# Four rotated heads in place of eight in a relative-attention and mixture-of-experts block

## The chip, the cores and the metric

One Trainium2 chip with eight cores. The kernel runs on all eight at once, each core on its own sequence of 512 positions; the cores don't talk to each other. The metric is the device time of the slowest core in microseconds. A core has five engines with an instruction queue each, worked off in order: PE (matrix products), DVE (VectorE), ACT (ScalarE), POOL (GpSimd) and SP (which only issues transfers here). They are held together by semaphores that the kernel raises and waits on by hand.

## What is computed

For x of shape (8, 512, 128), with 16 heads of 8 channels and 8 experts of which each token uses two:

```python
xn = _layernorm(x)
x  = x + attn(xn, ...) + ffn(xn, W13, W2, Wr)

# attn: layer norm again (gamma, beta), then
q, k, val = xn @ Wq + bq, xn @ Wk + bk, xn @ Wv + bv        # 16 heads of 8
p    = sinusoidal(512, 128) @ Wpos                          # positions, per head
AC   = einsum('bihd,bjhd->bhij', q + u, k)                  # content scores
BD   = relative_shift(einsum('bihd,jhd->bhij', q + v, p))   # position scores, shifted
out  = softmax((AC + BD) / sqrt(128)) @ val                 # then @ Wf + bf

# ffn: cw = the two largest router weights of each token, normalised
for e in range(8):
    x1, x3 = split(xf @ W13[e])                             # 344 hidden channels
    out += cw[:, e] * ((silu(x1) * x3) @ W2[e])
```

`relative_shift` puts a column of zeros before the 512 x 512 scores, reads the 512 x 513 numbers again as 513 rows of 512 and drops the first row: each row of scores is moved by another amount, and what falls out of a row's end comes from the next row.

## The kernel before, in words

A **unit** is one head's 128 rows of scores (a tile of 128 x 512); 16 heads of T = 4 tiles make UNITS = 64 units. All engines go through a loop of 66 steps, one unit per step, in a software pipeline that is written out by hand: in step s PE issues the content scores of unit s + 1 into the one bank `ac_ps` (`content_scores`, L647), DVE adds the position scores of unit s and finds the row's minimum of the negated sum (`add_scores`, L949), ACT takes the exponential (`softmax_exp`, L494), PE transposes unit s - 2 (`transposes`, L676), ACT and DVE copy the transposed tile out as a high and a low half-precision part (`evac_high` L499, `evac_low` L956), and PE multiplies unit s - 4 with the values (`weighted_v`, L689). The next unit's content scores wait until DVE has read `ac_ps`.

The position scores come in two ways. For a **written head** PE multiplies q + v with p (`position_scores`, L602), ACT copies each tile to the ring `bdw` (`evac_scores`, L483, at the steps of `evac_at`), SP writes the head to DRAM (`write_scores`, L263) and reads it back one word shifted into the ring `bdr` (`read_scores`, L270). The read is issued only after the write has landed; both rings have three places. For a **turned head** nothing leaves the chip: the shift of a sum of sines and cosines is a rotation of the query side. Per head PE forms two products (`angles`, L623), DVE multiplies them with cosines and sines (`turn_products`, L871 and L872), POOL adds them (`turn_sum`, L367), ACT rounds the sum (`turn_high`, L489) and POOL takes the rest (`turn_low`, L371). Then PE multiplies it with fixed encodings: the diagonal blocks in 24 matmuls (`diagonals`, L632 and L635), which DVE masks into `placed` (`place_diagonals`, L880 and L883), and everything off the diagonal in six matmuls per unit (three in the last tile) straight on top of the content scores (`turned_scores`, L661).

Heads 0 to NT - 1 are turned, the others are written; NT = 8. Heads go in groups of four (`GH`) for q, k and p, each group projected at once (`project_q` L588, `project_k` L592, `project_p` L585) and split by ACT and DVE (`hold_high`, `make_slot`). p is only projected for groups with written heads. In the loop's order two turned heads and two written ones alternate, eight units each.

The experts' work hangs on the same steps. `JOB_AT` gives the steps at which PE issues the 24 gate/linear jobs (three to an expert, six matmuls each, L708), with tanh on ACT (L505), the products on DVE (L987, L995) and the split into high and low on POOL (`split_hidden`). `DOWN_AT` gives the steps of the 16 half down projections (18 matmuls, L720), which ACT scales with the router's weights (`scale_expert`, L475) and POOL adds (`add_expert`). Projections and down halves share the bank `y_ps`, so each waits for what stood there to be copied out. `W13_AT` and `W2_AT` are the steps at which POOL splits the next expert's weights; SP's queue loads experts 3 to 7 between the writes and reads, each after the split that frees its staging buffer.

Of the kernel before, what the change touches and what calls it, by code (L numbers as in the profile page):

```python
# [13 lines left out]
P = 128  # L14
# [7 lines left out]
def build(nc, x, W13, W2, wproj, colsd, rowsd, wf, wpos_t, table, masks, order, trig, encoded, out):  # L22
# [22 lines left out]
    NT = 2 * GH  # L45
# [11 lines left out]
    order_of_heads = [h for n in range(NG) for h in (2 * n, 2 * n + 1, NT + 2 * n, NT + 2 * n + 1)]  # L57
# [3 lines left out]
    ORDER = {"p": (2, 3), "q": (0, 2, 3, 1), "k": (0, 2, 1, 3)}  # L61
    Q_AT, K_AT, P_AT = {6: 3, 14: 1}, {4: 2, 16: 1, 22: 3}, {8: 3}
# [15 lines left out]
    W13_AT = {2: 1, 9: 2, 18: 3, 22: 4, 29: 5, 35: 6, 43: 7}  # L78
    W2_AT = {5: 0, 13: 1, 20: 2, 26: 3, 32: 4, 38: 5, 45: 6, 53: 7}

    evac_at = {0: 2, 1: 3}
    for d, first in enumerate((2, 6, 12, 20, 27, 34, 42), start=1):
        for t in range(T):
            evac_at[first + t] = T * d + t

    with ExitStack() as ctx:
# [91 lines left out]
        p_ps = {2: y_ps, 3: y_ps}  # L178
        q_ps = (tp_ps[0], y_ps, tp_ps[1], y_ps)
# [69 lines left out]
        def _(sp):  # L249
# [56 lines left out]
            write_scores(7)  # L306
            read_scores(7)
# [7 lines left out]
        def _(pool):  # L315
# [76 lines left out]
            def norm_heads(n, last=False):  # L392
# [6 lines left out]
                for i, dst in enumerate((heads0,) if last else (heads0, heads)):  # L399
                    u = slice(i * 2 * T, (i + 1) * 2 * T)  # L400
                    pool.tensor_tensor(dst[:, :, 2 * n:2 * n + 2, :].rearrange("p t g d -> p g t d"),
                                       tmp[:, u, :].rearrange("p (g t) d -> p g t d", t=T),
                                       rs[:, u].rearrange("p (g t) -> p g t", t=T).unsqueeze(3).broadcast_to([P, 2, T, HD]),
                                       ALU.mult).then_inc(s["heads_made"], 1)
# [765 lines left out]
```

## Time and profile before

| | before |
|---|---|
| median of 3 runs | 221.4 us (221.35 to 222.24) |
| span of the profiled execution, slowest core | 220.2 us |
| spans of the eight cores | 210.9 to 220.2 us |
| busy on that core | PE 183.8, DVE 156.3, ACT 140.1, POOL 125.4 us |
| chain that ended last, by engine | PE 56%, DVE 16%, issue 10%, ACT 8%, POOL 6%, DMA 3% |
| moved by DMA | 24.03 MB |

Matmul ends are modelled and matmuls overlap in the records, so PE's busy time overstates its work; starts of instructions are the better measure. A step's length is read from one start of the score addition (L949) to the next. The clock is TensorE's, as a share of 2.4 GHz: a stretch is granted either all or half of it. "Idle before" is an engine's idle time just ahead of an instruction with what ended it.

### The profile page before, as it was taken

How to read it: one execution, taken by the hardware profiler on the slowest of the kernel's cores; microseconds unless marked ns; L12 is line 12 of the kernel's file. 1: busy time of each engine (PE TensorE's matmuls, PEld its weight loads, DVE VectorE, ACT ScalarE, POOL GpSimd, SP SyncE). 2: the span in 40 equal slices, each digit the busy share in tenths (PEclk: the TensorE clock that was granted, in tenths of full speed). 3: DMA queues.
4: the chain of work that ended last, by engine and by line, in shares of the span. 5: the costliest groups of instructions: out<-in, count | busy, mean ns of one | idle time of the engine just before them, and what ended most of it. 6: DMA issues, size and time to landing. Idle time of an engine off the chain costs nothing.

```text
span 220.2 us, 4945 instructions; the slowest of 8 cores (210.9 to 220.2 us)
## 1 busy us (share of the span) xinstructions
PE 183.8 (84%) x1716; PEld 124.0 (56%) x1716; DVE 156.3 (71%) x338; ACT 140.1 (64%) x264; POOL 125.4 (57%) x165
## 2 busy tenths in 40 slices
PE   0296999883869995999899988989979999998864
PEld 0142446452248754667547647657567676766653
DVE  0627966886894866687697695876877978779752
ACT  2566444585372886268858776686777875678852
POOL 8373038434253557059798498596985983365210
PEclk9999559998585996799969999999999999999997
DMA  6983016392387543500444345304500450000001
GB/s 134 261 213 124 0 72 124 89 289 42 156 160 130 191 152 139 191 1 3 120 170 191 100 191 193 96 1 194 191 3 0 195 192 3 0 4 0 3 0 48
DMA packets 8175, 24.03 MB, mean 109 GB/s; under 512 B 1176, under 2 KB 4184, under 8 KB 6104
## 3 DMA queue, kind: packets, MB, share of 16 engines
q1 hardware_dynamic: 7864, 23.45, 34.7%
q8 instruction: 14, 0.23, 0.5%
q10 hardware_dynamic: 288, 0.28, 0.5%
q14 instruction: 9, 0.07, 0.2%
HBM read 15.06 MB, written 8.67 MB: 108 GB/s over the span
## 4 chain that ended last, share of the span: by engine, by line
PE 56%; DVE 16%; issue 10%; ACT 8%; POOL 6%; DMA 3%; DVEq 0%; ACTq 0%; POOLq 0%
PE bank L708 11%; PE bank L676 7%; PE bank L661 7%; PE bank L647 6%; PE bank L720 6%; PE bank L632 3%; DVE PTl L956 3%; PE bank L635 3%; PE bank L689 3%; DVE hb L987 3%; DMA acc<-x 3%; ACT hb L505 2%; PE bank L592 2%; PE bank L588 2%; DVE bdr L949 2%
## 5 line engine op out<-in xcount | busy, mean ns | idle before, releaser
L494 ACT ACTIVATE bdr<-bdr,nmax 128x512 f32<-128x512 f32 x64 | 46.2, 723 | 23.3 <-DVE nmax L949 23.0
L956 DVE TENSOR_TENSOR PTl<-bank,PTh 128x512 f16<-128x512 f32 x64 | 43.5, 682 | 3.6 <-ACT PTh L499 3.5
L676 PE MATMUL bank<-tab,bdr 128*128 128x128 f32 x256 | 40.1, 281 | 3.2 <-DVE PTl L956 2.7
L499 ACT ACTIVATE PTh<-bank 128x512 f16<-128x512 f32 x64 | 37.5, 589 | 8.1 <-PE bank L676 7.9
L708 PE MATMUL bank<-xnT,w 128*128 128x512 f16 (+1 forms) x144 | 38.7, 409 | 1.5 <-DVE placed L883 1.2
L676 PEld LDWEIGHTS bank<-tab,bdr 128*128 128x128 f32 x256 | 29.8, 145 | 15.2 <-issue 10.1
L647 PE MATMUL bank<-slot_k,slot_qu 32*128 32x512 f16 x64 | 25.9, 405 | 12.1 <-DVE nmax L949 10.3
L386 POOL TENSOR_SCALAR hh<-hb 128x512 f16<-128x512 f32 (+1 forms) x24 | 14.8, 618 | 29.8 <-DVE hb L995 29.0
L389 POOL TENSOR_TENSOR hl<-hb,hh 128x512 f16<-128x512 f32 (+1 forms) x24 | 27.8, 1158 | 2.0
L949 DVE CUSTOM_DVE_ANT_0 bdr<-bank,placed 128x512 f32<-128x512 f32 x32 | 22.0, 688 | 8.3 <-PE bank L661 8.0
L987 DVE SCALAR_TENSOR_TENSOR hb<-hb,bank 128x512 f32<-128x512 f32 (+1 forms) x24 | 16.5, 685 | 14.4 <-ACT hb L505 14.4
L505 ACT ACTIVATE hb<-bank 128x512 f32<-128x512 f32 (+1 forms) x24 | 14.3, 597 | 19.0 <-PE bank L708 18.5
L708 PEld LDWEIGHTS bank<-xnT,w 128*128 128x128 f16 (+1 forms) x144 | 14.8, 110 | 19.8 <-issue 10.4
L949 DVE CUSTOM_DVE_ANT_0 bdr<-bank,bdr 128x512 f32<-128x512 f32 x32 | 21.9, 684 | 3.9 <-PE bank L647 3.5
L661 PE MATMUL bank<-enc,turned_q 128*128 128x383 f16 (+5 forms) x144 | 22.7, 289 | 0.4 <-DVE turned_q L1018 0.4
L689 PE MATMUL bank<-vv,PTh 128*128 128x17 f16 x256 | 20.8, 171 | 1.2 <-DVE PTl L956 1.1
L483 ACT ACTIVATE bdw<-bank 128x512 f32<-128x512 f32 x32 | 19.1, 599 | 2.9 <-PE bank L602 2.9
L689 PE MATMUL bank<-vv,PTl 128*128 128x17 f16 x256 | 20.5, 170 | 0.0
L689 PEld LDWEIGHTS bank<-vv,PTh 128*128 128x128 f16 x256 | 18.7, 96 | 1.6 <-issue 1.0
L720 PE MATMUL bank<-w,hh 128*128 128x128 f16 (+1 forms) x192 | 18.8, 225 | 0.0
L720 PE MATMUL bank<-w,hl 128*128 128x128 f16 (+1 forms) x96 | 17.8, 224 | 0.0
L367 POOL TENSOR_TENSOR xn<-xn 128x512 f32<-128x512 f32 x7 | 8.9, 1269 | 15.0 <-DVE xn L872 15.0
(131 smaller groups left out, 338.4 us busy)
## 6 DMA issues: line engine op xcount, KB each, us to landing
scratch<-bdw SPq DMA_DIRECT2D x8, 1026.0 KB, 6.6
bdr<-scratch SPq DMA_DIRECT2D x8, 1024.0 KB, 4.9
wstage<-W SPq DMA_DIRECT2D x8, 344.0 KB
w2stage<-W SPq DMA_DIRECT2D x8, 128.0 KB
trig_sb<-trig SPq DMA_DIRECT2D x1, 640.0 KB, 9.3
enc<-encoded SPq DMA_DIRECT2D x1, 513.0 KB, 10.2
w2stage<-W SPq DMA_DIRECT2D x8, 44.0 KB
tab<-table SPq DMA_DIRECT2D x1, 320.0 KB, 6.9
```

What stands on the lines that cost most here:

```text
L389: pool.tensor_tensor(hl[0:w, e % 2, f, :], hb[0:w, j % HB, :], hh[0:w, e % 2, f, :], ALU.subtract).then_inc(s["hidden_lo"], 1)
L494: act.activation(e, e, ACT.Exp, bias=nmax[:, k % GU:k % GU + 1], scale=-1.0).then_inc(s["exp_done"], 1)
L499: act.activation(PTh[:, k % PTR, :], turned_bank(k)[:, :], ACT.Copy).then_inc(s["hi_made"], 1)
L647: mm = pe.matmul(ac_ps[:, :], slot["qu"][r, n, t * P:(t + 1) * P], slot["k"][r, n, :], start=True, stop=not turned(k))
L661: mm = pe.matmul(dst, q, e, start=False, stop=(m == len(below + above) - 1))
L676: mm = pe.transpose(turned_bank(k)[:, c * P:(c + 1) * P], scores_of(k)[:, c * P:(c + 1) * P], idf)
L689: mm = pe.matmul(pv_ps[:, i * VC:(i + 1) * VC], pt[:, k % PTR, c * P:(c + 1) * P], vv[:, c, h, 0:VC], start=(m == 0), stop=(m == len(parts ...
L708: mm = pe.matmul(dst[0:w, :], w13[:, wp, e % WR, o + P * f:o + P * f + w], xnT[:, xp, :], start=(m == 0), stop=(m == len(TERMS) - 1))
L720: mm = pe.matmul(y, (hl if hp else hh)[0:w, e % 2, f, t * P:(t + 1) * P], w2[0:w, wp, e % WR, f, :], start=(m == 0), stop=(m == len(parts) ...
L949: V.tensor_tensor_reduce(out=scores_of(k), in0=ac_ps[:, :], in1=moved, scale=-SCALE, scalar=3.0e38, op0=ALU.add, op1=ALU.min, accum_out=nm ...
L956: V.tensor_tensor(PTl[:, k % PTR, :], turned_bank(k)[:, :], PTh[:, k % PTR, :], ALU.subtract).then_inc(s["lo_made"], 1)
L987: V.scalar_tensor_tensor(out=h, in0=h, scalar=1.0, in1=x1_ps[0:w, :], op0=ALU.add, op1=ALU.mult).then_inc(s["gate_done"], 1)
```

## The change

NT goes from 8 to 4: heads 0 to 3 stay turned, heads 4 to 15 are written. The order of heads becomes turned 0, 1, written 0, 1; turned 2, written 2, 3, 4; turned 3, written 5, 6, 7; written 8 to 11. p is projected for groups 1 to 3 instead of 2 and 3, the groups are projected in the order 0, 1, 2, 3, and the steps of projections, evacuations, jobs, down halves and weight splits are laid anew, with the waits that follow from shared banks. In SP's queue the loads of experts 3 and 4 move ahead of the read of head 1 and of head 2. The normalisation of finished heads takes the new spans of turned and written heads. The load of `wpt` and its split on POOL halve. The dimension of the DRAM scratch and the host's layout of weights follow NT.

```diff
-    NT = 2 * GH
+    NT = GH
...
-    order_of_heads = [h for n in range(NG) for h in (2 * n, 2 * n + 1, NT + 2 * n, NT + 2 * n + 1)]
+    T_OF, D_OF = ((0, 2), (2, 3), (3, 4), (4, 4)), ((0, 2), (2, 5), (5, 8), (8, 12))
+    order_of_heads = [h for t, d in zip(T_OF, D_OF) for h in (*range(*t), *range(NT + d[0], NT + d[1]))]
...
-    ORDER = {"p": (2, 3), "q": (0, 2, 3, 1), "k": (0, 2, 1, 3)}
-    Q_AT, K_AT, P_AT = {6: 3, 14: 1}, {4: 2, 16: 1, 22: 3}, {8: 3}
+    ORDER = {"p": (1, 2, 3), "q": (0, 1, 2, 3), "k": (0, 1, 2, 3)}
+    Q_AT, K_AT, P_AT = {12: 2, 33: 3}, {4: 1, 21: 2, 42: 3}, {14: 2, 35: 3}
...
-    ANGLES_AT = {-1: 1, 7: 2, 13: 3, 23: 4, 29: 5, 39: 6, 45: 7}
+    ANGLES_AT = {-1: 1, 7: 2, 23: 3}
     DIAG = 3
-    JOB_AT = (0, 3, 5, 8, 11, 14, 17, 19, 21, 22, 24, 27, 28, 30, 33, 35, 37, 38, 40, 43, 46, 49, 52, 55)
-    DOWN_AT = (10, 12, 18, 20, 25, 27, 31, 34, 37, 40, 42, 44, 50, 52, 59, 61)
+    JOB_AT = (0, 3, 5, 8, 11, 13, 15, 18, 20, 22, 24, 27, 29, 32, 34, 37, 39, 41, 44, 46, 48, 51, 53, 55)
+    DOWN_AT = (9, 11, 17, 19, 23, 25, 30, 31, 38, 40, 45, 47, 52, 54, 58, 60)
...
-    W13_AT = {2: 1, 9: 2, 18: 3, 22: 4, 29: 5, 35: 6, 43: 7}
-    W2_AT = {5: 0, 13: 1, 20: 2, 26: 3, 32: 4, 38: 5, 45: 6, 53: 7}
+    W13_AT = {2: 1, 9: 2, 17: 3, 24: 4, 31: 5, 38: 6, 45: 7}
+    W2_AT = {5: 0, 13: 1, 19: 2, 26: 3, 33: 4, 40: 5, 47: 6, 54: 7}
...
-    for d, first in enumerate((2, 6, 12, 20, 27, 34, 42), start=1):
+    for d, first in enumerate((2, 9, 13, 18, 25, 30, 34, 38, 42, 46, 50), start=1):
...
             write_scores(1)
+            load_expert(3)
             read_scores(1)
             write_scores(2)
-            load_expert(3)
+            load_expert(4)
             read_scores(2)
-            load_expert(4)
             write_scores(3)
             read_scores(3)
+            write_scores(4)
             load_expert(5)
-            write_scores(4)
             read_scores(4)
+            write_scores(5)
             load_expert(6)
-            write_scores(5)
             read_scores(5)
+            write_scores(6)
             load_expert(7)
-            write_scores(6)
             read_scores(6)
...
+            for d in range(7, ND):
+                write_scores(d)
+                read_scores(d)
...
                 if step in Q_AT:
-                    if Q_AT[step] == 3:
-                        pe.wait_ge(s["slot_k"], slots_made("k", 2))
-                    else:
-                        pe.wait_ge(s["y_scaled"], 2)
+                    pe.wait_ge(s["y_scaled"], 2 if Q_AT[step] == 2 else 8)
                     project_q(Q_AT[step])
                 if step in K_AT:
-                    if K_AT[step] == 2:
+                    if K_AT[step] == 1:
                         pe.wait_ge(s["lg_copied"], 1)
-                    elif K_AT[step] == 1:
-                        pe.wait_ge(s["slot_qu"], slots_made("qu", 1))
                     else:
-                        pe.wait_ge(s["y_scaled"], 4)
+                        pe.wait_ge(s["y_scaled"], 4 if K_AT[step] == 2 else 10)
                     project_k(K_AT[step])
                 if step in P_AT:
-                    pe.wait_ge(s["slot_qu"], slots_made("qu", 3))
+                    pe.wait_ge(s["slot_qu"], slots_made("qu", P_AT[step]))
                     project_p(P_AT[step])
                 if step == HEADS0_AT:
-                    pe.wait_ge(s["heads_made"], 2 * NG - 1)
+                    pe.wait_ge(s["heads_made"], 2 * (NG - 1))
```

## Rows read from the trace of the kernel before

**Rows 1.** The page of the profile, its first line.

```profile
span 220.2 us, 4945 instructions; the slowest of 8 cores (210.9 to 220.2 us)
```

**Rows 2.** The list of cores: span and mean granted clock.

```profile
core 3: 220.2 us, clock 0.915
core 4: 210.9 us, clock 0.960
```

**Rows 3.** Stretches: length; busy PE, PEld, DVE, ACT, POOL; clock; DMA share; GB/s.

```profile
154.70:175.60 20.90, 19.02 (x215) 13.54 (x214) 17.11 (x36) 16.15 (x32) 17.29 (x24) 1.00 0.24 98
175.60:195.50 19.90, 19.21 (x223) 14.25 (x220) 15.68 (x36) 12.77 (x24) 12.22 (x18) 1.00 0.16 54
195.50:209.00 13.50, 11.60 (x134) 8.48 (x134) 11.28 (x30) 11.87 (x22) 5.22 (x8) 1.00 0.01 2
```

**Rows 4.** Timeline, DVE L949: start, length, what (turned reads placed, written bdr).

```profile
71.20 0.69 DVE L949 CUSTOM_DVE_ANT_0 bdr<-bank,bdr 128x512 f32<-128x512 f32 x1 [1.27 <-PE bank L647]
...
187.41 0.69 DVE L949 CUSTOM_DVE_ANT_0 bdr<-bank,placed 128x512 f32<-128x512 f32 x1 [0.18 <-PE bank L661]
...
189.19 0.69 DVE L949 CUSTOM_DVE_ANT_0 bdr<-bank,placed 128x512 f32<-128x512 f32 x1 [0.48 <-PE bank L661]
...
198.74 0.68 DVE L949 CUSTOM_DVE_ANT_0 bdr<-bank,bdr 128x512 f32<-128x512 f32 x1
...
202.75 0.69 DVE L949 CUSTOM_DVE_ANT_0 bdr<-bank,bdr 128x512 f32<-128x512 f32 x1
...
205.11 0.69 DVE L949 CUSTOM_DVE_ANT_0 bdr<-bank,bdr 128x512 f32<-128x512 f32 x1 [0.61 <-PE bank L647]
```

**Rows 5.** Timeline, PE, 117.9 to 119.7: score matmuls and a head's diagonals.

```profile
117.93 0.39 PE L647 MATMUL bank<-slot_k,slot_qu 32*128 32x512 f16 x1
117.93 0.38 PE L602 MATMUL bank<-slot_p,slot_qv 32*128 32x512 f16 x1
118.25 0.34 PE L632 MATMUL bank<-enc,turned_q 128*128 128x128 f16 x3
...
119.61 0.60 PE L676 MATMUL bank<-tab,bdr 128*128 128x128 f32 x4
```

**Rows 6.** Timeline, DVE: the products of one turned head, and what follows.

```profile
111.78 0.68 DVE L871 TENSOR_TENSOR xn<-bank,trig_sb 128x512 f32<-128x512 f32 x1
...
112.98 0.68 DVE L956 TENSOR_TENSOR PTl<-bank,PTh 128x512 f16<-128x512 f32 x1
```

**Rows 7.** Chain that ended last, 130 to 137 us: start, length, what.

```profile
132.79 1.23 POOL xn L367
...
134.76 1.10 POOL turned_q L371
```

**Rows 8.** Groups by line: out<-in xcount, busy us, mean ns, idle before, releasers.

```profile
L483 ACT ACTIVATE bdw<-bank 128x512 f32<-128x512 f32 x32 | 19.1, 599 | 2.9 <-PE bank L602 2.9
...
L585 PE MATMUL bank<-tab,wp 128*128 128x512 f32 x4 | 3.1, 867 | 0.0
```

**Rows 9.** Timeline, ACT: operations back to back.

```profile
51.73 0.76 ACT L465 ACTIVATE held_qv<-bank,biasm,msk 128x512 f16<-128x512 f32 x1
52.39 0.77 ACT L465 ACTIVATE held_qu<-bank,biasm,msk 128x512 f16<-128x512 f32 x1
```

**Rows 10.** Timeline, POOL: the low part of the last hidden tile.

```profile
200.72 1.15 POOL L389 TENSOR_TENSOR hl<-hb,hh 88x512 f16<-88x512 f32 x1
```

**Rows 11.** Timeline, SP: a write's issue and its read's, after landing.

```profile
42.18 0.32 SPq L263 DMA_DIRECT2D scratch<-bdw  x1
52.96 0.32 SPq L270 DMA_DIRECT2D bdr<-scratch  x1
...
171.20 0.32 SPq L263 DMA_DIRECT2D scratch<-bdw  x1
175.85 0.32 SPq L270 DMA_DIRECT2D bdr<-scratch  x1
```

**Rows 12.** Line L270, the reads: time to landing.

```profile
DMA to landing us min/median/max: 4.7/4.9/7.2
```

More of the change, by code:

```diff
@@ L177, in build @@
         x1T_ps, x2T_ps, lg_ps, v_ps = bd_ps, y_ps, y_ps, pv_ps
-        p_ps = {2: y_ps, 3: y_ps}
-        q_ps = (tp_ps[0], y_ps, tp_ps[1], y_ps)
+        p_ps = {1: y_ps, 2: y_ps, 3: y_ps}
+        q_ps = (tp_ps[0], tp_ps[1], y_ps, y_ps)
         k_ps = (pv_ps, y_ps, y_ps, y_ps)
@@ L289, in _ @@
             write_scores(1)
+            load_expert(3)
             read_scores(1)
             write_scores(2)
-            load_expert(3)
+            load_expert(4)
             read_scores(2)
-            load_expert(4)
             write_scores(3)
             read_scores(3)
+            write_scores(4)
             load_expert(5)
-            write_scores(4)
             read_scores(4)
+            write_scores(5)
             load_expert(6)
-            write_scores(5)
             read_scores(5)
+            write_scores(6)
             load_expert(7)
-            write_scores(6)
             read_scores(6)
-            write_scores(7)
-            read_scores(7)
+            for d in range(7, ND):
+                write_scores(d)
+                read_scores(d)
             sp.wait_ge(s["heads_added"], 1)
@@ L398, in norm_heads @@
                 ge(pool, "sums_inv", n + 1)
[L399 to L404, printed above, removed]
+                spans = ((heads0, T_OF[n], 0), (heads, D_OF[n], T_OF[n][1] - T_OF[n][0]))
+                if last:
+                    spans = ((heads, (ND - 4, ND - 2), 0),)
+                for dst, (a, b), at in spans:
+                    if b > a:
+                        u = slice(at * T, (at + b - a) * T)
+                        pool.tensor_tensor(dst[:, :, a:b, :].rearrange("p t g d -> p g t d"),
+                                           tmp[:, u, :].rearrange("p (g t) d -> p g t d", t=T),
+                                           rs[:, u].rearrange("p (g t) -> p g t", t=T).unsqueeze(3).broadcast_to(
+                                               [P, b - a, T, HD]),
+                                           ALU.mult).then_inc(s["heads_made"], 1)
             def add_biases():
@@ L533, in _ @@
             hold_high(0, "qu")
-            hold_high(2, "qv")
-            hold_high(2, "p")
+            hold_high(1, "qv")
+            hold_high(1, "p")
             turn_high(0)
-            hold_high(2, "qu")
+            hold_high(1, "qu")
             act.wait_ge(s["v_mm"], 1)
@@ L739, in _ @@
             pe.wait_ge(s["x2Tq_made"], 1)
-            project_q(2)
+            project_q(1)
             pe.wait_ge(s["wp4_made"], 1)
-            project_p(2)
+            project_p(1)
             angles(0)
@@ L762, in _ @@
                     if k == 1:
-                        pe.wait_ge(s["slot_qu"], slots_made("qu", 2))
+                        pe.wait_ge(s["slot_qu"], slots_made("qu", 1))
                     transposes(k)
@@ L815, in _ @@
                     if kind == "down":
-                        if what == (0, 0):
-                            pe.wait_ge(s["slot_p"], slots_made("p", 3))
-                        elif what == (1, 0):
-                            pe.wait_ge(s["slot_k"], slots_made("k", 1))
-                        elif what == (2, 0):
-                            pe.wait_ge(s["slot_k"], slots_made("k", 3))
+                        if what in ((0, 0), (2, 0), (5, 0)):
+                            pe.wait_ge(s["slot_k"], slots_made("k", {0: 1, 2: 2, 5: 3}[what[0]]))
+                        elif what in ((1, 0), (4, 0)):
+                            pe.wait_ge(s["slot_p"], slots_made("p", {1: 2, 4: 3}[what[0]]))
                         down(*what)
@@ L974, in norm_last_heads @@
                 ge(dve, "out_copied", NG + 1)
+                ge(dve, "heads_made", 2 * NG - 1)
                 V.tensor_tensor(tmp[:, u, :], ob[:, u, 0:HD], outs[:, u, HD:2 * HD], ALU.add).then_inc(s["out_summed"], 1)
@@ L1018, in _ @@
             V.tensor_tensor(turned_q[:, 0, 1, 0:S], turn_a, turned_q[:, 0, 0, 0:S], ALU.subtract).then_inc(s["angle_lo"], 1)
-            make_slot(2, "p")
-            make_slot(2, "qv")
-            make_slot(2, "qu")
+            make_slot(1, "p")
+            make_slot(1, "qv")
+            make_slot(1, "qu")
             dve.wait_ge(s["x_hi"], 1)
@@ L1138, in column @@
         return np.asarray(a).reshape(D, 1)
-    NT = 2 * GH
+    NT = GH
     columns = []
```

## The prediction, made before the changed kernel was seen to run

> **What bounds the kernel now.** I read the list of cores first: core 3 sets the time with 220.2 us at a mean granted clock of 0.915, core 4 needs 210.9 at 0.960 [rows 1, 2]. Two cores run the same program on data of the same shape, so some 9 us of the slowest core are lost in stretches granted 1.2 GHz in place of 2.4. All sums below are made for core 3's profiled span; the median of the runs shown, 221.4, lies 1.2 above that span and is taken to lie so again.
>
> Next I cut the span at the units' score additions (DVE L949), eight units to a stretch, and asked for busy time by stretch. From 131 us on core 3 holds the full clock. In 175.6 to 195.5, all turned heads, PE is busy 19.21 of 19.9 us; in 154.7 to 175.6, written heads with half the steps evacuating, PE 19.02, DVE 17.11 and ACT 16.15 of 20.9; in the last eight units, written heads with almost no expert work, ACT 11.87 and PE 11.60 of 13.5 [rows 3]. So no engine is full in every stretch: PE's ordered queue sets the pace where expert work and turned heads stand in it, and the ring between its single score bank `ac_ps` and DVE's addition sets the pace elsewhere.
>
> The length of one step is read from the starts of L949 in DVE's timeline. A turned unit with nothing else in its step lasts 189.19 - 187.41 = 1.78 us; three written units with nothing else last 202.75 - 198.74 = 4.01, that is 1.34 each; one with half a down projection lasts 205.11 - 202.75 = 2.36 [rows 4]. These are the scales for what follows.
>
> **What is removed.** Four heads of eight change from turned to written.
>
> First, 16 units lose the six (in a head's last tile three) matmuls of `turned_scores`, and their additions wait for less. Bare, a unit gains 1.78 - 1.34 = 0.44 [rows 4]. In a step that DVE or ACT paces it gains less, perhaps 0.2; where PE paces, about 0.5. I take 0.4: 6.4 us, between 3.2 and 8.
>
> Second, four `diagonals` with their placing go. On PE one lasts from 118.25 to 119.61, 1.36 us [rows 5]; then DVE places for another two operations before it can add the next scores, so the price lies above 1.36 and below 2.7. The stretches give it: the turned stretch of 19.9 us has one gate/linear job more than the last one of 13.5 and one diagonal, otherwise the same two down halves [rows 3]. Of the 6.4 us between them 8 x 0.44 = 3.5 are the units; the job's six matmuls, a step of about 2.4 in place of 1.34, take 1.1 or a little more; some 1.6 remain for the diagonal. 4 x 1.6 = 6.4, between 5.4 and 8.
>
> Third, four `angles` go: two PE matmuls, and on DVE the two products from 111.78 to 112.98, 1.2 us [rows 6]. DVE has spare time in part of these steps, so 0.2 to 1.2 each; I take 0.7: 2.8 us, between 0.8 and 4.8.
>
> Fourth, GpSimd loses four angle sums and four low parts. It is not the bound, but twice its backlog is on the chain: there `turn_sum` takes 1.23 and `turn_low` 1.10 us between splits that PE waits for [rows 7]. I credit 0.8, between 0 and 2.4. ACT also loses four `turn_high`. The halved `wpt` load lies beside later loads and is costed at nothing; without that cover it would be worth some tenths, as would the shorter split of `wpt`.
>
> Together 16.4 us, between 9.4 and 23.
>
> **What is added.** Sixteen position-score tiles: a PE matmul, an ACT evacuation, and for four heads a write of 1 MB and a read of 1 MB. On PE the matmul runs beside the content-score matmul: both start at 117.93 and the next instruction follows at 118.25, although each is 0.38 or 0.39 long [rows 5]. On ACT the copy is 599 ns long [rows 8], but an ACT operation of 0.76 that starts at 51.73 is followed by the next at 52.39, so back to back each costs 0.1 less than it lasts [rows 9]: about 0.5. Between 0 (hidden) and 0.5 (ACT paces) each; I take 0.1, nearer the cover, as ACT was idle 23% of the nearest stretch, the one with four evacuations [rows 3]: 1.6 us, up to 8.
>
> One more group's positions are projected in the loop (P2 and P3, before only P3): 867 ns for each of its two overlapping records on PE [rows 8], a hold on ACT, a subtraction on DVE. I take 1.0, between 0.7 and 2.2.
>
> Moved steps. Q2 stands at step 12 behind a wait for the second scaled output of expert 0, whose down half is issued at step 11. What waits there is all of PE's queue, so also the next transposes; ACT still has an exponential, a copy and the scaling to do: 0.5, between 0 and 2. Half a down projection of expert 7 comes one step earlier, at 58; its hidden low part was ready at 200.72 + 1.15 = 201.87 [rows 10], and PE would stand there about 201.25: 0.6, between 0 and 0.6. In the other direction, four steps held a job and a down half together, now one does; as these sums are additive I cost that at nothing, between a gain of 1 and a loss of 0.5. The loads of experts 3 and 4 move one place in SP's queue. Expert 3 now waits for GpSimd's split ahead of the read of written head 1; that read was issued at 52.96 [rows 11] for an addition at 71.20 [rows 4], so 13 us cover it beside its own 4.9 [rows 12], and it is costed at nothing.
>
> Together 3.7 us, between 0 and 13. Net 16.4 - 3.7 = 12.7, so the span becomes 207.5 and the time 208.7; I give 209. A cross-check: a dense stretch of the new plan (steps 40 to 47) is the old one of 20.9 us less a diagonal 1.6 and the angles 0.7 to 1.4, plus four evacuations 0.4 and a projection 0.8, plus half a job 0.6 and less a down half 1.0: 18.4 to 19.1 us.
>
> **Rivals.** (a) *ACT becomes the bound in steps 30 to 53.* For: evacuations run there in almost every step. The last eight units held ACT 11.87 us [rows 3]; a dense stretch adds eight copies of 0.6, three gates of about the same and a hold of 0.8, 19.2 us. If ACT can't be more than the 88% busy it was there, the stretch lasts 21.9, some 3 over the cross-check, and 2.75 such stretches add 8: 217. With the overlap of 0.1 per operation [rows 9] the sum is 17.8 and the stretch 20.2, which adds 4: 213. I price it at 215. Against: nothing holds ACT to 88%, it waited there for DVE's scores.
>
> (b) *The trip through DRAM comes late: slower than before.* SP issues a head's read only when its write has landed. Late in the kernel that took 175.85 - 171.20 = 4.65 us, but 52.96 - 42.18 = 10.8 early on, just behind a read [rows 11]; the reads took 4.7 to 7.2, the median 4.9 [rows 12]. In the new plan the last written head is evacuated at step 53 and used at 60: seven steps, four with expert work of 2.4 to 2.7, two bare ones of 1.34 and one down half of 2.4 plus 0.6, about 15 us, and heads follow each other every 9.5 to 10 us. A pair of 4.65 + 4.9 fits; a write of 10.8 with a read of 7.2 (18) does not. Then the first head is 3 us late and each of the seven behind it 10.8 - 9.5 = 1.3 more: 12 us, 221 to 223. It decides from a write of about 9.5 us on. Against: the later the pair, the faster it was, and in the stretch 154.7 to 175.6 the DMA engines were busy 0.24 of the time [rows 3], so that twice as many heads leave them half idle.
>
> The Trainium skill (DMA: Bandwidth & Descriptors, Bandwidth, the measured table) has 6.15 us for a 1 MB transfer of a core whose neighbour is idle, and says that two cores streaming from one HBM domain share it, 358 GB/s each in place of 425. An estimate from that page is 2 x 6.15 x 425/358 = 14.6 us for write and read, at the edge of the window. The late writes here, all eight cores running, agree with neither figure: they are faster. The early one is slower than both.
>
> (c) *The clock.* The early half keeps its low-clock stretches, or the slowest core has more of them: 9.3 us lie between cores 3 and 4 [rows 2]. Half of that more gives 213 to 215; without them, 204.
>
> **How the numbers follow.** The forecast, 204 to 213, gets 0.46; faster still 0.06; rival (a), 212 to 219, 0.18; (c) on its bad side 0.08; (b) 0.12; and 0.10 for a wait among the moved steps that takes the whole gain or more, 219 to 224. Half a per cent, 1.1 us, is about what this kernel's measurement can tell from no change. Under 220.3 lie the first four, less a little: 0.76. Within 0.5%: 0.08, from (a)'s end and the last case. Above: 0.16, (b) and part of the last. The range 204 to 220.5 leaves out the two tails, about 0.2.
>
> **What would show it.** Right: matmuls of `turned_scores` and `diagonals` halved (144 to 72, 192 to 96); bare written units still at 1.2 to 1.4 us; dense steps with a job or a down half near 2.4, and PE still the busiest engine in steps 30 to 53. (a) shows as ACT above 90% in that stretch, with PE's position or gate matmuls idle behind ACT; (b) as L949 of a head's first tile waiting for the read, and writes over 9 us; the moved Q2 as PE idle at step 12 behind ACT's scaling. The forecast is wrong if a step with a job on a written unit takes 2.8 or more, or if GpSimd's splits stand on the chain oftener than before.

## The result, and the profile after

| | before | after |
|---|---|---|
| median of the runs taken side by side | 221.8 us (221.35 to 222.24) | 227.98 us (226.49 to 230.86) |
| after over before, with 95% interval | | 1.026 [1.015, 1.036] |
| span of the profiled execution, slowest core | 220.2 us | 229.1 us |
| busy PE, DVE, ACT, POOL | 183.8, 156.3, 140.1, 125.4 us | 183.2, 147.4, 147.0, 115.3 us |
| moved by DMA | 24.03 MB | 32.28 MB |

Some executions of either kernel, the profiled one of the changed kernel among them, are slower as a whole at a lower granted clock; a ratio leaves them out, a median doesn't, and where no ratio is given too few others remain.

The forecast was 209 us, so the change did the opposite: slower by 2.6%, outside the range. The page of the changed kernel, in part: the span, the engines, the granted clock in slices, the chain that ended last and the two transfers of the trip:

```profile
span 229.1 us, 4607 instructions; the slowest of 8 cores (218.0 to 229.1 us)
...
PE 183.2 (80%) x1558; PEld 121.9 (53%) x1558; DVE 147.4 (64%) x323; ACT 147.0 (64%) x277; POOL 115.3 (50%) x157
...
PEclk9996569976999999979979997979798559955575
...
DMA 44%; PE 26%; issue 11%; DVE 10%; ACT 6%; POOL 1%; SPq 0%; DVEq 0%; ACTq 0%; POOLq 0%
...
scratch<-bdw SPq DMA_DIRECT2D x12, 1026.0 KB, 12.5
bdr<-scratch SPq DMA_DIRECT2D x12, 1024.0 KB, 6.7
```

Of the engines only ACT is busier than before, by 7 us; transfers, 3% of the chain before, are 44% of it. A write now takes 12.5 us from issue to landing. On the page of the kernel before:

```profile
scratch<-bdw SPq DMA_DIRECT2D x8, 1026.0 KB, 6.6
bdr<-scratch SPq DMA_DIRECT2D x8, 1024.0 KB, 4.9
```

The chain names who follows whom; the timeline of SP on the same core shows it (L264 issues a write, L271 a read):

```profile
141.04 0.43 SPq L264 DMA_DIRECT2D scratch<-bdw  x1
153.49 0.32 SPq L271 DMA_DIRECT2D bdr<-scratch  x1
153.85 0.60 SPq L264 DMA_DIRECT2D scratch<-bdw  x1
166.49 0.32 SPq L271 DMA_DIRECT2D bdr<-scratch  x1
...
178.58 0.43 SPq L264 DMA_DIRECT2D scratch<-bdw  x1
190.02 0.32 SPq L271 DMA_DIRECT2D bdr<-scratch  x1
190.39 0.42 SPq L264 DMA_DIRECT2D scratch<-bdw  x1
```

This answers to [rows 11]. Each write goes out 0.4 us behind a read and holds up the next read for 11.4 to 12.6 us, so the heads follow each other every (190.39 - 141.04) / 4 = 12.3 us, where the four steps of a head need 9.4 if nothing is late (18.8 us for eight steps in run 12 below). DVE pays at each head's first tile (timeline, L949; the first row waited for the read issued at 153.49, and the second starts as the one issued at 203.41 lands):

```profile
160.60 0.69 DVE L949 CUSTOM_DVE_ANT_0 bdr<-bank,bdr 128x512 f32<-128x512 f32 x1 [2.31 <-DMA bdr<-scratch]
...
208.48 0.69 DVE L949 CUSTOM_DVE_ANT_0 bdr<-bank,bdr 128x512 f32<-128x512 f32 x1 [5.16 <-issue]
```

Behind such waits the granted clock falls to 1.2 GHz for some steps (the late digits of PEclk above; its share is 0.80 from 160 to 180 us and 0.76 from 180 to 200, where the slowest core of the kernel before held 1.00). So rival (b), given 0.12, happened. The experiments ask why a write that took 4.65 us in [rows 11] takes 12.

### The profile page after: what moved, and what is told of

The parts are those of the page before. It is cut to its first block, busy times and chain, and to the rows that moved or that the text cites. A ratio compares the mean times of both kernels' runs of the same rounds, so it can differ in the third digit from the quotient of the medians.

```text
span 229.1 us, 4607 instructions; the slowest of 8 cores (218.0 to 229.1 us)
## 1 busy us (share of the span) xinstructions
PE 183.2 (80%) x1558; PEld 121.9 (53%) x1558; DVE 147.4 (64%) x323; ACT 147.0 (64%) x277; POOL 115.3 (50%) x157
## 2 busy tenths in 40 slices
DMA packets 9326, 32.28 MB, mean 141 GB/s; under 512 B 1304, under 2 KB 4440, under 8 KB 6232
## 3 DMA queue, kind: packets, MB, share of 16 engines
q1 hardware_dynamic: 9016, 31.72, 59.4%
## 4 chain that ended last, share of the span: by engine, by line
DMA 44%; PE 26%; issue 11%; DVE 10%; ACT 6%; POOL 1%; SPq 0%; DVEq 0%; ACTq 0%; POOLq 0%
DMA scratch<-bdw 35%; DMA bdr<-scratch 7%; PE bank L683 5%; PE bank L727 4%; PE bank L715 4%; PE bank L654 3%; DVE bdr L949 2%; DVE PTl L956 2%; DMA acc<-x 2%; PE bank L696 1%; PE bank L668 1%; DVE hb L988 1%; ACT bdw L490 1%; PE bank L595 1%; ACT hb L512 1%
## 5 line engine op out<-in xcount | busy, mean ns | idle before, releaser
L949 DVE CUSTOM_DVE_ANT_0 bdr<-bank,bdr 128x512 f32<-128x512 f32 x48 | 32.9, 686 | 33.3 <-issue 16.7
L683 PE MATMUL bank<-tab,bdr 128*128 128x128 f32 x256 | 48.0, 321 | 4.1 <-DVE PTl L956 3.7
L683 PEld LDWEIGHTS bank<-tab,bdr 128*128 128x128 f32 x256 | 36.1, 168 | 19.0 <-issue 8.7
L715 PE MATMUL bank<-xnT,w 128*128 128x512 f16 (+1 forms) x144 | 42.6, 441 | 1.6 <-POOL w L342 0.8
L490 ACT ACTIVATE bdw<-bank 128x512 f32<-128x512 f32 x48 | 28.5, 597 | 4.3 <-PE bank L609 4.3
L715 PEld LDWEIGHTS bank<-xnT,w 128*128 128x128 f16 (+1 forms) x144 | 15.0, 114 | 21.1 <-issue 11.4
L727 PE MATMUL bank<-w,hh 128*128 128x128 f16 (+1 forms) x192 | 22.4, 248 | 0.3 <-ACT ysb L482 0.2
L609 PE MATMUL bank<-slot_p,slot_qv 32*128 32x512 f16 x48 | 21.0, 442 | 0.4 <-ACT bdw L490 0.4
L727 PE MATMUL bank<-w,hl 128*128 128x128 f16 (+1 forms) x96 | 21.1, 248 | 0.0
L727 PEld LDWEIGHTS bank<-w,hh 128*128 128x128 f16 (+1 forms) x192 | 16.9, 112 | 5.0 <-issue 4.2
L654 PEld LDWEIGHTS bank<-slot_k,slot_qu 32*128 32x128 f16 x64 | 5.9, 92 | 25.5 <-DVE nmax L949 18.2
## 6 DMA issues: line engine op xcount, KB each, us to landing
scratch<-bdw SPq DMA_DIRECT2D x12, 1026.0 KB, 12.5
```

The costliest lines, as they stand in the source:

```text
L490: act.activation(bdw[:, d % WRING, t, 1:S + 1], scores_bank(b)[:, :], ACT.Copy).then_inc(s["bd_out"], 1)
L609: pe.matmul(scores_bank(b)[:, :], slot["qv"][r, n, t * P:(t + 1) * P], slot["p"][r, n - TG, :], start=True, stop=True).then_inc(s["bd_mm"], 1)
L654: mm = pe.matmul(ac_ps[:, :], slot["qu"][r, n, t * P:(t + 1) * P], slot["k"][r, n, :], start=True, stop=not turned(k))
L683: mm = pe.transpose(turned_bank(k)[:, c * P:(c + 1) * P], scores_of(k)[:, c * P:(c + 1) * P], idf)
L715: mm = pe.matmul(dst[0:w, :], w13[:, wp, e % WR, o + P * f:o + P * f + w], xnT[:, xp, :], start=(m == 0), stop=(m == len(TERMS) - 1))
L727: mm = pe.matmul(y, (hl if hp else hh)[0:w, e % 2, f, t * P:(t + 1) * P], w2[0:w, wp, e % WR, f, :], start=(m == 0), stop=(m == len(parts) ...
```

## Experiments

Theories at the start: **A**, the serial order in SP's queue (write, landing, read, next write); **B**, the bytes that eight cores move at once; **C**, not the transfers but the new order of steps. **D** came up on the way: how a write's packets lie in DRAM. "Write" and "read" below are the page's medians from issue to landing; a transfer's landing is its completion, which releases whoever waits for it. The kernel before, run beside them, had medians of 218.0 to 222.0 us.

**1. No wait for the write just issued.**

```diff
-                ge(sp, s_written[d % WRING], 16 * (d // WRING + 1))
+                o = max(d - 2, 0)
+                ge(sp, s_written[o % WRING], 16 * (o // WRING + 1))
...
-                             scratch[d, S:S * (S + 1)].rearrange("(p w) -> p w", p=P)).then_inc(s_read[d % RING], 16)
+                             scratch[o, S:S * (S + 1)].rearrange("(p w) -> p w", p=P)).then_inc(s_read[d % RING], 16)
```

> The changed kernel, but each read fetches the head written two before it (a head whose write landed long ago), so no read waits for the write just issued; the same bytes move through the same queue, and the scores added are those of another head. Theory A (the order write, landing, read, next write in one queue sets a period of 12 us per head, landing times included): 208 to 213 us, writes still issued about every 9.6 us. Theory B (the bytes are too many for what eight cores get from memory at once): writes and reads still need 12 us per head, 222 to 228. Theory C (not the transfers, but the new order of steps and the lower clock): 224 or more.

223.6 us. The last seven writes on the slowest core went out 11.9 us apart on average; a write landed 12.3 us after its issue, reads took 14.4:

```profile
scratch<-bdw SPq DMA_DIRECT2D x12, 1026.0 KB, 12.3
bdr<-scratch SPq DMA_DIRECT2D x12, 1024.0 KB, 14.4
```

Far from A's 208 to 213: with the wait gone, the transfers stay slow.

**2. Half the tiles through DRAM** (the others add the cosine table).

```diff
+                sp.dma_start(scratch[d].rearrange("(p w) -> p w", p=P)[:, 0:T // 2 * (S + 1)],
+                             bdw[:, d % WRING, 0:T // 2, :].rearrange("p t s -> p (t s)")).then_inc(s_written[d % WRING], 16)
...
+                             scratch[d, 0:S * (S + 1)].rearrange("(p w) -> p w", p=P)[:, 0:T // 2 * S]).then_inc(s_read[d % RING], 16)
...
-                    moved = scores_of(k)
+                    moved = scores_of(k) if t < T // 2 else cos_sb
```

> The changed kernel with two of each written head's four tiles going through DRAM (half the bytes, the same order of waits); the other two tiles have a constant table added in place of their position scores. A and B both: the trip falls from 19 us to 11 or less and 207 to 213 us come out, which is what the forecast's sum of the engines' work was made for. C: 224 or more.

210.67 us, 0.966 [0.953, 0.978] of before; writes 3.6, reads 3.7 us, slowest core 207.4. C falls: the new plan runs at the forecast's time once the trip is short. I took it for B. But half rows also leave gaps between the packets in DRAM, which I saw only at run 11.

**3. The next write ahead of the read**, from head 5 on.

```diff
+            write_scores(6)
             read_scores(5)
-            write_scores(6)
             load_expert(7)
-            read_scores(6)
             for d in range(7, ND):
                 write_scores(d)
-                read_scores(d)
+                read_scores(d - 1)
+            read_scores(ND - 1)
```

> The changed kernel with one change in the sync queue's order: from written head 5 on the next head's write is issued ahead of the read of the head before, so the write no longer waits for the landing of the one before it. A: the period falls to the 9.6 us of four steps, reads come at most 1 to 2 us late: 211 to 218. B: writes and reads only get slower as more are in flight: 222 to 228.

250.13 us; both theories missed. From step 36 on every head but the last was late on the slowest core, by 3.7 to 8.7 us. The wait of write d + 1 is for the evacuation of head d + 1, and read d now stands behind it in SP's queue, while the evacuation waits for steps that wait for read d. An order in a queue is a dependence too.

**4. Writes issued from ACT's queue**, reads and loads stay on SP.

```diff
+                if step in evac_at and evac_at[step] % T == T - 1:
+                    write_scores(evac_at[step] // T)
```

> The changed kernel with the writes issued from ACT's queue right after the last evacuation of a head, the reads and loads staying in the sync queue. A: 208 to 215, as no write waits for another's landing any more. B: 222 to 228, with both queues' transfers longer.

221.41 us, 1.015 [1.004, 1.026]. Writes 10.5, reads 6.7. Transfers fall from 44% to 25% of the chain when a write needn't go behind the wait for the one before; the rest stays. So A holds in part, as an amplifier. How much it is worth is not settled: 6.5 us by the medians, but 2 by the ratios 1.026 and 1.015, whose intervals overlap.

**5. Half-precision words.** All tiles, half the bytes; the position scores are rounded to half precision on the way.

```diff
-        scratch = nc.dram_tensor("scratch", [ND, S * (S + 1)], F32).ap()
+        scratch = nc.dram_tensor("scratch", [ND, S * (S + 1)], F16).ap()
-        bdw = sb("bdw", [P, WRING, T, S + 1])
+        bdw = sb("bdw", [P, WRING, T, S + 1], F16)
+        bdh = sb("bdh", [P, RING, T, S], F16)
...
+                    moved = bdh[:, d % RING, t, :]
```

> The changed kernel with the position scores carried through DRAM as half-precision words: bdw, the scratch and a new landing ring bdh are F16, so each head's write and read are 0.5 MB in place of 1 MB; the addition reads bdh and still writes F32 into bdr. Order, queue, steps and number of transfers are untouched, and all four tiles of all twelve heads still go through DRAM (no table in their place). If the bytes are what makes the trip late: writes of 3 to 6 us, reads of 3.5 to 4.6 as in the run with half the tiles, no waits at steps 28, 40, 44, 48, 52, 56 and 60, and 207 to 212 us, under the kernel before by 4 to 6%. If the fixed part of a transfer (issue, landing notice, queue order) or the number of heads is the cause: writes stay above 8 us and the time stays above 219. If half-precision input makes the addition on DVE dearer or the copy on ACT slower, bare written units move away from 1.21 to 1.41 us.

210.07 us, 0.963 [0.953, 0.974]. Writes 7.1 on the slowest core and 4.1 to 7.3 on the others, reads 3.5, no head late. Half the bytes are enough, but 0.5 MB in 7.1 us is no faster per byte than 1 MB in 12.5.

**6. The kernel before with the same words.**

> The kernel before with the same half-precision trip through DRAM (8 written heads). If the kernel before has its trip well hidden, as its late reads that wait for nothing say, it stays at 218 to 221 us, and the difference to the changed kernel with the same words (207 to 212 expected) is the worth of the change with the DRAM cost removed: 8 to 13 us, the forecast's sum being 12.7. If the eight written heads already cost it something (the early write of 10.8 us), it drops to 213 to 217.

219.62 us, 1.004 [0.997, 1.011]: the trip cost the kernel before nothing that this shows. The change with its DRAM cost removed is worth 0.963 against 1.004, some 4% or 9 us.

**7 and 8. Short reads, short writes.** Full writes and a quarter of each read; then the mirror of it.

```diff
-                             scratch[d, S:S * (S + 1)].rearrange("(p w) -> p w", p=P)).then_inc(s_read[d % RING], 16)
+                             scratch[d, S:S * (S + 1)].rearrange("(p w) -> p w", p=P)[:, 0:S]).then_inc(s_read[d % RING], 16)
```

> The changed kernel with full writes, but each read fetches only the first of the four tiles; the other three additions take the cosine table, so the output is not the attention's. Per head and core 1.25 MB move in place of 2. It asks whether a write is slow because the core's own previous read shares its queue, or because eight cores write 1 MB each in the same 10 us. Own read: writes fall to 5 to 8 us, the head's pair to 8 to 11, no waits, 207 to 212 us. Writes of the eight cores among themselves: writes stay at 9 to 12 us, some waits stay, 214 to 222 us. For scale: the kernel before had writes of 7 to 8.5 us on most cores without an own read beside them.

> The mirror of it: from the fourth written head on only the first tile is written, and each read fetches a full megabyte of one of the first three heads, so the output is not the attention's. Per head and core again 1.25 MB. If it is the sum of bytes that matters, this and the run with short reads come out alike, 207 to 214 us, with reads of 4.6 to 5.5. If writing is the dear direction (packets of 8208 bytes, not a power of two), this one is faster than the one with short reads by 3 us or more; if reading is, slower by as much.

210.93 and 209.11 us, 0.960 [0.943, 0.977] and 0.957 [0.940, 0.973]: alike. With short reads a few heads were late on three cores, by up to 2.7 us, with short writes none. But with short reads a write still takes 9.2 us, so the core's own read explains some 3 of the 12.5 us and not the rest. Where those 9 us go is in the transfers of core 0, 30 to 42 us (40 slices of 0.3 us: busy share of the 16 transfer engines in tenths):

```profile
DMA  0009999999910400100000000000000023943409
```

and in SP's timeline of the same core (start, length, what):

```profile
30.14 0.33 SPq L264 DMA_DIRECT2D scratch<-bdw  x1
38.81 0.33 SPq L271 DMA_DIRECT2D bdr<-scratch  x1
```

The write's last packet is over at 33.6 us. Then the engines idle, but for two short transfers that aren't the write's, for over 5 us until the landing releases the read. A share of 0.24 of busy engines says nothing about this wait.

**9. Last down projections back at steps 59 and 61**, on the half-precision trip.

```diff
-    DOWN_AT = (..., 52, 54, 58, 60)
+    DOWN_AT = (..., 52, 54, 59, 61)
```

> The changed kernel with the half-precision trip, and the last expert's two half down projections put back from steps 58 and 60 to 59 and 61, where they stood in the kernel before. It prices one term of the forecast by itself: half a down projection one step earlier was costed at 0.6 us, the wait for GpSimd's low part. In the half-precision run PE waits 0.63 us there, but the steps that end units 60 to 63 last 4.2, 2.35, 2.06 and 1.21 us (9.8) against 1.41, 2.35, 1.21 and 2.03 (7.0) in the kernel before. If the wait alone is the price, the time falls by 0.6, to 209.5; if the steps are as they were before, by 2.8, to 207.3, because the second half at 61 then lies beside the wait for the finished heads.

204.87 us, 0.941 [0.937, 0.946], the best of all. The starts of L949 (L950 here) for the last units, on core 6:

```profile
185.38 0.69 DVE L950 CUSTOM_DVE_ANT_0 bdr<-bank,bdh 128x512 f32<-128x512 f32 x1
...
187.74 0.69 DVE L950 CUSTOM_DVE_ANT_0 bdr<-bank,bdh 128x512 f32<-128x512 f32 x1 [0.61 <-PE bank L655]
...
188.95 0.68 DVE L950 CUSTOM_DVE_ANT_0 bdr<-bank,bdh 128x512 f32<-128x512 f32 x1
...
190.97 0.69 DVE L950 CUSTOM_DVE_ANT_0 bdr<-bank,bdh 128x512 f32<-128x512 f32 x1 [0.58 <-PE bank L655]
```

2.36, 1.21 and 2.02 us, with 1.41 ahead of them: the 7.0 us of the kernel before, against 9.8 in run 5. By steps 2.8 us come from this (what they were is told under the terms, below); the medians differ by 5.2, with intervals too wide to say more.

**10. Three of four tiles**, F32, edited as run 2.

> The changed kernel, F32, with three of the four tiles through DRAM (the fourth addition takes the cosine table, so the output is not the attention's): 1.5 MB per head and core, between the runs with half (1 MB, 210.7 us) and the change itself (2 MB, 228). It looks for the point from which the late trip decides, which the prediction put at a write of 9.5 us. If it decides there, this run lies at it: writes of 8 to 10 us, reads of 4.7 to 5.5, few waits, 209 to 214 us. If the cost grows in proportion to the bytes, half way: 217 to 221 us.

209.36 us, 0.963 [0.956, 0.970]; writes 6.3, reads 4.9. On no core was a head late with three quarters of the bytes, and the last quarter costs 18.6 us by the medians, some 14 by the ratios 0.963 and 1.026. A cost in proportion to the bytes makes no such step. What the last quarter also does: it closes the gaps, so that each packet of 8208 bytes begins where the one before ends.

**11 and 12. The same bytes, laid otherwise.** Run 11 puts the partitions' rows 8704 bytes apart; run 12 drops the pad column, so that packets of 8192 bytes lie back to back. Order, queue and number of packets are the changed kernel's. The read changes with the write: each partition takes back the first 8192 bytes of its own row, so what is left out is the shift.

```diff
-        scratch = nc.dram_tensor("scratch", [ND, S * (S + 1)], F32).ap()
+        scratch = nc.dram_tensor("scratch", [ND, P * 2176], F32).ap()
...
-                sp.dma_start(scratch[d].rearrange("(p w) -> p w", p=P),
+                sp.dma_start(scratch[d].rearrange("(p w) -> p w", p=P)[:, 0:T * (S + 1)],
...
-                             scratch[d, S:S * (S + 1)].rearrange("(p w) -> p w", p=P)).then_inc(s_read[d % RING], 16)
+                             scratch[d].rearrange("(p w) -> p w", p=P)[:, 0:T * S]).then_inc(s_read[d % RING], 16)
```

> The changed kernel, F32, with as many bytes in as many packets, but each partition's 8208 bytes land 8704 bytes apart in DRAM (17 times 512) in place of back to back, and the read takes each partition's first 8192 bytes back, so the scores come back unshifted and the output is not the attention's. In the run with short reads a write's 128 packets were over 3.5 us after its issue, and the landing came at 8.7: 5 us lie behind the last packet, where the core's transfer engines idle. With three of four tiles, whose rows leave gaps in DRAM, they were over after 2.9 and landed at 4.6. Theory D: back-to-back packets that begin and end inside the same memory line hold the landing up. Then writes here take 4.6 to 6 us, the waits at 28 to 60 go, and the time is 207 to 213 us. Theory B, bytes of eight cores alone: nothing changes, 224 to 231 us, writes 10 to 13.

> The changed kernel, F32, with 2048 words of each partition written back to back and aligned (8192 bytes, no pad column, 0.2% fewer bytes) and read back the same way, so again unshifted and not the attention's output. It splits theory D: if packets that share a line are the cause, aligned ones don't share any, and this run is as fast as the one with gaps, 207 to 213 us; if it is rows that follow each other without a gap, it stays at 224 to 231 us while the one with gaps is fast. By theory B both stay at 224 to 231.

208.47 us, 0.942 [0.925, 0.960], and 208.37, 0.948 [0.934, 0.962]. Two megabytes per head, and not a head late: B falls, D holds. Run 12, the page's chain and transfers:

```profile
PE 44%; DVE 21%; ACT 14%; issue 12%; POOL 5%; DMA 2%; DVEq 0%; ACTq 0%; POOLq 0%
...
scratch<-bdw SPq DMA_DIRECT2D x12, 1024.0 KB, 4.5
bdr<-scratch SPq DMA_DIRECT2D x12, 1024.0 KB, 6.1
```

Its transfers, core 0, the same slices of 0.3 us:

```profile
DMA  0009999999930001091259999996000000000099
```

And its SP's timeline there:

```profile
30.18 0.33 SPq L264 DMA_DIRECT2D scratch<-bdw  x1
34.15 0.33 SPq L271 DMA_DIRECT2D bdr<-scratch  x1
```

The packets of these two writes are busy in the same slices, and the landing follows them by half a microsecond in place of five.

That is not the whole cost, as the changed kernel's own transfers show. Core 2's first write goes out at 30.97 us there and its read at 40.51, and the last packet is over only at 38.1 (the same slices):

```profile
DMA  0000009999984345949833500300000000000099
```

Over the whole run as many packets take the transfer engines 59.4% of 229.1 us, 136 us, in the changed kernel and 44.2% of 208.3, 92 us, in run 12 (first the changed kernel's page, then run 12's; packets, MB, share of the 16 engines' span):

```profile
q1 hardware_dynamic: 9016, 31.72, 59.4%
q1 hardware_dynamic: 9016, 31.70, 44.2%
```

No read goes ahead of a core's first write, so that one also answers whether the changed read is what helps. In the changed kernel its packets were over after 3.5 to 7.1 us on the eight cores and the landing followed 1.8 to 5.6 us later; in runs 11 and 12 it was 3.5 us, and 0.35 to 0.9 later. So the write's layout does it, and the cost is both: slower packets and a later landing.

**13 to 16. What about the layout?** As run 11, with rows 8272, 8224, 8256 and 16400 bytes apart.

> As the run with rows 8704 bytes apart, but 8272 bytes apart: 64 bytes of gap between rows, so no two packets touch the same 64 bytes, while packets start at multiples of 16 only, as in the changed kernel. Output unshifted, so not the attention's. If it is where a packet starts: writes of 8 to 13 us, landings 2 to 3 us behind the last packet, waits at steps 28 to 60, 219 to 230 us. If it is packets that touch: writes of 4 to 5.5, 207 to 211 us.

> Rows 8224 bytes apart: packets start at multiples of 32 bytes, gap 16. Output unshifted, so not the attention's. If 32 bytes are enough for a start: writes of 4 to 5.5 us, 207 to 211. If not, as the run with starts at 16: 219 to 230.

> Rows 8256 bytes apart: packets start at multiples of 64 bytes, gap 48. Output unshifted, so not the attention's. If 64 bytes are enough: writes of 4 to 5.5 us with the landing about 0.5 behind the last packet, 207 to 211. If only larger multiples help: 219 to 230.

> Rows 16400 bytes apart (8192 + 8208): no packets touch, and the starts modulo 8192 are the changed kernel's, multiples of 16 bytes within 2 KB. Output unshifted, so not the attention's. If touching packets are the cause: writes of 4.5 to 6 us, 207 to 211 us. If the crowd of unaligned ends at the same offsets modulo 8192 is: writes of 8 to 12 us, waits at steps 28 to 60, 218 to 229.

| rows apart (bytes) | packets start at multiples of | gap | write | time |
|---|---|---|---|---|
| 8208 (the change) | 16 | 0 | 12.5 us | 227.98 us |
| 8272 | 16 | 64 | 5.7 | 209.90 |
| 8224 | 32 | 16 | 7.8 | 211.41 |
| 8256 | 64 | 48 | 5.4 | 209.84 |
| 8704 | 512 | 496 | 4.3 | 208.47 |
| 16400 | 16 | 8192 | 5.0 | 209.82 |
| 8192 (no pad) | 8192 | 0 | 4.5 | 208.37 |

The row of 16400 has the changed kernel's starts, modulo 8192 as well, and is fast: neither the start nor crowded offsets is the cause. Of these rows only the slow kernel has unaligned packets that touch. The start adds little: 5.0 to 5.7 us against 4.3 and 4.5, more only where the gap is 16; there some heads were late again, by up to 4.6 us.

**17. Touching packets at different times**, in the kernel's own layout, F32.

```diff
+                for c in range(2):
+                    sp.dma_start(scratch[d].rearrange("(p c w) -> c p w", c=2, p=P // 2)[c],
+                                 bdw[c::2, d % WRING, :, :].rearrange("p t s -> p (t s)")).then_inc(s_written[d % WRING], 16)
```

> The changed kernel, F32, its own layout and output; each head's write is issued as two transfers of 64 packets, first the even partitions, then the odd ones, so that touching packets are in different transfers. If touching packets must meet in time to cost anything, and 0.5 MB sent between them is enough: writes of 5 to 7 us, 208 to 213 us. If the touch costs whenever both land within the same few microseconds, or the offsets modulo 8192 are the cause: 222 to 230 us.

215.11 us (211.38 to 221.13), between the two forecasts: by the medians some 13 of the 20 us come back, with full-precision words and the right output; the executions spread too widely to say more. Both transfers still lie in flight together for a while, and here and there a head was late (transfers are 14% of the chain).

## Why the prediction was wrong

**The step that failed** is the one on rival (b): "Against: the later the pair, the faster it was, and in the stretch 154.7 to 175.6 the DMA engines were busy 0.24 of the time, so that twice as many heads leave them half idle." On it the forecast put the trip through DRAM at nothing. Both halves fail.

The late pair of [rows 11] is core 3's, and most cores of the same profile don't have it: the last write took 4.6 to 5.1 us on cores 2, 3 and 4, but 6.9 to 8.7 on the other five. Core 0's last write and read before the change:

```profile
165.01 0.32 SPq L263 DMA_DIRECT2D scratch<-bdw  x1
173.23 0.32 SPq L270 DMA_DIRECT2D bdr<-scratch  x1
```

8.2 us in place of 4.65; the row that I priced by came from one core alone. And the engines were not left half idle: in the same stretch of the changed kernel they were busy 0.69 of the time (core 4, columns as in [rows 3]).

```profile
154.70:175.60 20.90, 15.09 (x140) 9.89 (x141) 12.07 (x26) 14.04 (x29) 11.86 (x15) 0.92 0.69 199
```

Nor is the share a measure of a trip that waits behind its packets: run 7 waits with idle engines, and run 12 has no head late at 0.57 (below). What the runs showed in place of the step is that the write, taken at 4.65 us, needs 12.5, because its unaligned packets touch: 4.3 and 4.5 where they don't (runs 11 and 12). The rival's own arithmetic was sound: it decides "from a write of about 9.5 us on", the write came to 12.5, and its 1.3 us a head became 12.3 - 9.4 = 2.9. It gave 221 to 223. On core 4 the heads at 28, 40, 44, 48, 52, 56 and 60 were late, together by 22.2 us, and steps behind them ran at the low clock. The whole, between the change and run 12, is 227.98 - 208.37 = 19.6 us by the medians and some 17 by the ratios 1.026 and 0.948.

The Trainium skill (DMA: Bandwidth & Descriptors, How a descriptor splits into AXI transactions) has transactions begin at 256-byte boundaries, so an estimate by it is 33 of them for an unaligned packet of 8208 bytes against 32 for an aligned one of 8192. The trace agrees where the packets leave gaps: in the first writes a packet takes 0.32 to 0.35 us in run 13 and 0.32 in run 12. Where they touch it doesn't, with up to 0.6 us in those of the changed kernel. The Trainium skill (same page, Latency and other measured facts) puts most of a transfer's fixed cost into the receipt from memory, 0.2 us on average and 2 at high load; here the landing of a first write trails its last packet by 0.35 to 0.9 us without touching packets, and by 1.8 to 5.6 with them. The estimate that the prediction took from the Trainium skill (same page, Bandwidth, the measured table), 14.6 us for a write and a read, lay nearer than my row, but by luck: the pair took 12.5 + 6.7 = 19.2 us with touching packets and 4.5 + 6.1 = 10.6 without, with all eight cores at work in both.

**The engine side** came out as a sum: span 207.5 and time 209 forecast; a profiled span of 208.3 and a median of 208.37 in run 12, 207.9 and 209.36 in run 10. It is luck in part, as one term below was short by some 2 us that the others made up. Core 0, where run 12 held the full clock over that stretch, gives the dense steps 40 to 47 (length; busy PE, PEld, DVE, ACT, POOL; clock; DMA share; GB/s):

```profile
137.20:156.00 18.80, 16.96 (x179) 11.68 (x177) 14.18 (x31) 16.68 (x33) 13.22 (x17) 1.00 0.57 218
```

18.8 us against 18.4 to 19.1 forecast (the terms listed there add up to 18.7 to 19.4) and 20.9 in [rows 3]. PE is busy 90% of it and ACT 89%. Rival (a) would have had the stretch at 20.2 or more; ACT came close to being the bound, and was not.

**The terms.** Bare written units last 1.21 to 1.41 us as forecast, `turned_scores` has 72 matmuls. Q2's projection waits 0.69 us for ACT's scaling (0.5 taken). The down half one step earlier was mis-sized: PE waits 0.64 for its low part, as costed, but 2.8 us were lost by steps (run 9). A second wait stands alone now that lay beside the down halves at 59 and 61, 1.11 us for the copy of finished heads (`ob`), and the step behind it, 3.21 us long, runs at 0.56 of the clock. In run 9 as in the kernel before neither wait shows and the clock stays at 1.00. This is the cover that a moved step leaves behind, and I had not named it. Core 0 in run 12 shows the two waits on PE and the starts of L949, with 2.75, 2.36, 3.21 and 1.40 us between them:

```profile
182.13 0.28 PE L727 MATMUL bank<-w,hh 128*128 128x128 f16 x2 [0.64 <-POOL hl L391]
...
185.95 0.17 PE L696 MATMUL bank<-vv,PTh 128*128 128x17 f16 x1 [1.11 <-DVE ob L963]
...
181.54 0.68 DVE L949 CUSTOM_DVE_ANT_0 bdr<-bank,bdr 128x512 f32<-128x512 f32 x1
184.29 0.69 DVE L949 CUSTOM_DVE_ANT_0 bdr<-bank,bdr 128x512 f32<-128x512 f32 x1 [1.31 <-PE bank L654]
186.65 0.69 DVE L949 CUSTOM_DVE_ANT_0 bdr<-bank,bdr 128x512 f32<-128x512 f32 x1 [0.61 <-PE bank L654]
189.86 0.69 DVE L949 CUSTOM_DVE_ANT_0 bdr<-bank,bdr 128x512 f32<-128x512 f32 x1 [1.92 <-PE bank L654]
191.26 0.69 DVE L949 CUSTOM_DVE_ANT_0 bdr<-bank,bdr 128x512 f32<-128x512 f32 x1
```

**What stays open.** What it is that touching packets share was not shown, nor why touching costs less in other runs: the kernel before has touching packets too, and a core's median write takes 5.3 to 8.4 us there (late ones 4.6 to 5.1 on cores 2, 3 and 4), against 9.9 to 12.5 after the change. Part of that step is the wait behind a read in the queue (runs 4 and 7). Core 3 ran some 6 us behind the others, but the cores' clocks can't be laid over each other in the traces, so that neighbours are to blame was not shown. In runs 2 and 10 writes with gaps landed no faster for their size than run 16's full ones; that was not followed up.

## What to carry to other kernels

Price a transfer that stands between two steps from issue to landing, on every core, and in the state that the change will bring; the busy share of the transfer engines leaves the wait for the landing out. A write whose packets are unaligned and follow each other without a gap should be tried once with a gap, or in half-precision words, before the order around it is changed. In this kernel the gap found the cause but is no remedy, as the shift needs the rows back to back; of the runs with the right output the half-precision ones were the fastest (210.07 and, with run 9's edit, 204.87 us). When a step is moved, ask what it had covered at its old place.

## What the runs showed of the hardware

With eight cores at work, a 1 MB write in 128 packets of 8208 bytes lands after 12.5 us where the packets touch (5.3 to 8.4 in the kernel before, with eight written heads for twelve) and after 4.3 to 5.7 where 48 bytes or more lie between them; packets of 8192 bytes at multiples of 8192 may touch and land after 4.5. In a core's first write the touching packets were over after 3.5 to 7.1 us and the landing trailed the last by 1.8 to 5.6 us, against 3.5 and 0.35 to 0.9 without the touch (runs 11 and 12). Sending the even rows ahead of the odd ones wins back about two thirds of the kernel's loss by the medians.
